# Experts' rows found by an inverted slot table, moved by indirect transfers beside the experts, and the layer-1 output projection moved on by one head group

### What is the reference?

```python
q, k = elu(x @ Wq.T + bq) + 1, elu(x @ Wk.T + bk) + 1
num = q @ (k.T @ v);  den = q @ k.sum(0) + 1e-6
x = x + (num / den) @ Wo.T
```

```python
topk_w, topk_idx = top_k(softmax(xf @ gate_w.T), 6)
flat_e = topk_idx.reshape(-1); order = argsort(flat_e)
pos = arange(T * 6) - offsets[flat_e[order]]
buf_tok = full((64, 64), T).at[flat_e[order], pos].set(order // 6, mode='drop')
gx = concat([xf, zeros])[buf_tok]                       # 64 x 64 x 256
g, u = split(einsum('ech,ehi->eci', gx, gate_up), 2)    # 2 x 96
eo = einsum('eci,eih->ech', silu(g) * u, down) * buf_w[..., None]
out = zeros.at[buf_tok].add(eo) + shared(xf)
```

### What was edited?

The experts' slot table is now made by slot instead of by token. The one-hot of the chosen expert (`hot1`, now bfloat16) is multiplied by the row number and by the pair number, the one-hot of the place (`at_slot`) is compared out, and 96 small products give for each slot whether it is used, its row and its pair. From these come `take_row` (which row of the stored normed tokens to gather) and `put_row` (where a slot's output goes, by token and rank). GpSimd gathers two blocks of 128 rows for each round and scatters two blocks of outputs, both beside the experts' products. The outputs are then loaded by plain transfers, one of 768 KB per tile of tokens, in a ring of four. The scatter target (6.3 MB instead of 4 MB) is zeroed in the first batch, after the context's loads instead of before. In the attention, the output projection of group `kh - 1` stands behind the denominators of group `kh`, on TensorE and on VectorE.

```diff
-BACK = 6
+BLOCKS = SLOTS // P
+PER_TILE = 16
+NOWHERE = PER_TILE * NT * P
...
-        eo = [carve([P, EG // 2, D]) for _ in range(2)]
+        eo = [carve([P, EG // 2, D]) for _ in range(RING)]
...
+        routed = carve([P, NT * K1, 3, E1], BF16)
+        hot1 = routed[:, :, 0, :].rearrange("p (i k) e -> p i k e", k=K1)
+        at_slot = carve([P, NT, K1, CAP], BF16)
+        hpos = kv_sum[:].rearrange("p c b e -> p (c b e)")[:, 0:NT * K1 * E1].rearrange("p (i k e) -> p i k e", k=K1, e=E1)
...
-        back = [carve([P, D]) for _ in range(BACK)]
-
-
-        gx_dram = nc.dram_tensor("gx_slots", [SLOTS, D], F32, kind="Internal").ap()
-        eo_dram = nc.dram_tensor("eo_slots", [SLOTS + 1, D], F32, kind="Internal").ap()
+        yb = [Carve(at_temporary)([P, K1, D])] + [carve([P, K1, D]) for _ in range(3)]
+
+
+        xn_dram = nc.dram_tensor("normed_rows", [TOK, D], F32, kind="Internal").ap()
+        y_dram = nc.dram_tensor("expert_rows", [NOWHERE, D], F32, kind="Internal").ap()
+        y_of_tile = y_dram.rearrange("(i v p) d -> i v p d", i=NT, p=P)
...
+            def outputs_of(kh):
+
+                for j in range(NT // 2):
+                    n = f"o {kh} {j}"
+                    bank = V.put(n)
+                    pe.wait_ge(V.emptied, V.room(n))
+                    pe.wait_ge(V.emptied, V.empty(f"n {kh} {2 * j + 1}"))
+                    for i in range(2):
+                        for h in range(G1):
+                            mm = nc.tensor.matmul(bank[:, i * D:(i + 1) * D], attnT[:, h, (2 * j + i) * P:(2 * j + i + 1) * P],
+                                                  w_o1[:, kh * G1 + h, :], start=(i == 0 and h == 0), stop=(h == G1 - 1), skip_group_check=True)
+                    mm.then_inc(V.filled, 1)
...
+                if kh >= 1:
+                    outputs_of(kh - 1)
...
                 spread(B // 2 - 1)
-                for j in range(NT // 2):
-                    n = f"o {kh} {j}"
-                    bank = V.put(n)
-                    pe.wait_ge(V.emptied, V.room(n))
-                    pe.wait_ge(V.emptied, V.empty(f"n {kh} {2 * j + 1}"))
-                    for i in range(2):
-                        for h in range(G1):
-                            mm = nc.tensor.matmul(bank[:, i * D:(i + 1) * D], attnT[:, h, (2 * j + i) * P:(2 * j + i + 1) * P],
-                                                  w_o1[:, kh * G1 + h, :], start=(i == 0 and h == 0), stop=(h == G1 - 1), skip_group_check=True)
-                    mm.then_inc(V.filled, 1)
+            outputs_of(KVH1 - 1)
...
+            bank = V.put("inverse")
+            pe.wait_ge(V.emptied, V.room("inverse"))
+            pe.wait_ge(onehots_ready, 1)
+            for n in range(NT * K1):
+                for u in range(2):
+                    mm = nc.tensor.matmul(bank[CAP * u:CAP * u + CAP, 0:3 * BLOCKS], at_slot[:, n // K1, n % K1, :], routed[:, n, :, u::2],
+                                          start=(n == 0), stop=(n == NT * K1 - 1), skip_group_check=True, tile_position=(0, CAP * u))
+            mm.then_inc(V.filled, 1)
...
-                    pe.wait_ge(gx_loaded[r], 16 * (it + 1))
+                    pe.wait_ge(gx_loaded[r], 32 * (it + 1))
...
-                    act.wait_ge(eo_stored[r % 2], 16 * (RING // 2 * it + r // 2 + 1))
-                    nc.scalar.copy(eo[r % 2].rearrange("p a d -> p (a d)"), psum[:, 4 + r % 2]).then_inc(eo_ready, 1)
-                    act.wait_ge(eo_ready, n + 1 + 2)
-                    rows_of = eo_dram[0:SLOTS, :].rearrange("(n a p) d -> n p a d", p=P, a=EG // 2)
-                    act.dma_start(rows_of[n], eo[r % 2]).then_inc(eo_stored[r % 2], 16)
+                    act.wait_ge(eo_free, n + 1)
+                    nc.scalar.copy(eo[r].rearrange("p a d -> p (a d)"), psum[:, 4 + r % 2]).then_inc(eo_ready, 1)
...
+                if kh >= 1:
+                    add_to_x(f"o {kh - 1}")
...
-                add_to_x(f"o {kh}")
+            add_to_x(f"o {KVH1 - 1}")
...
+            nc.vector.tensor_scalar(routed[:, :, 1, :], routed[:, :, 0, :], rowid[:], None, ALU.mult)
+            last = vsteps.mark(nc.vector.tensor_tensor(routed[:, :, 2, :], routed[:, :, 0, :],
+                                                       pairid[:].rearrange("p i k -> p (i k)").unsqueeze(2).to_broadcast([P, NT * K1, E1]), ALU.mult))
             bank = V.take("pos")
             dve.wait_ge(V.filled, V.full("pos"))
             pos = bank.rearrange("p (i e) -> p i e", e=E1)
             nc.vector.tensor_tensor(hpos, hot1, pos.unsqueeze(2).to_broadcast([P, NT, K1, E1]), ALU.mult).then_inc(V.emptied, 1)
             dve.wait_ge(V.emptied, V.empty("pos"))
             link(nc.vector.tensor_reduce(place, hpos, AX, ALU.add))
-            link(nc.vector.scalar_tensor_tensor(slot, atf1[:, :, 0:K1], float(CAP), place, ALU.mult, ALU.add))
-            link(nc.vector.tensor_scalar(over, place, float(CAP), None, ALU.is_ge))
-
-            link(nc.vector.scalar_tensor_tensor(to_slot, over, float(2 * SLOTS), slot, ALU.mult, ALU.add))
-
-            link(nc.vector.tensor_scalar(slot, slot, float(-SLOTS), None, ALU.add))
-            link(nc.vector.tensor_scalar(over, over, -1.0, 1.0, ALU.mult, ALU.add))
-            link(nc.vector.tensor_tensor(slot, slot, over, ALU.mult))
-            link(nc.vector.tensor_scalar(from_slot, slot, float(SLOTS), None, ALU.add))
+            nc.vector.tensor_tensor(at_slot, iota[:].unsqueeze(1).unsqueeze(1).to_broadcast([P, NT, K1, CAP]),
+                                    place.unsqueeze(3).to_broadcast([P, NT, K1, CAP]), ALU.is_equal).then_inc(onehots_ready, 1)
+
+            bank = V.take("inverse")
+            dve.wait_ge(V.filled, V.full("inverse"))
+            nc.vector.tensor_copy(source, bank[:, 0:3 * BLOCKS]).then_inc(V.emptied, 1)
+            dve.wait_ge(V.emptied, V.empty("inverse"))
+            used, row_of, pair_of = (source[:, k * BLOCKS:(k + 1) * BLOCKS] for k in range(3))
+            link(nc.vector.tensor_scalar(tile_of, pair_of, 1.0 / PER_TILE, None, ALU.mult))
+            link(nc.vector.tensor_copy(tile_at, tile_of))
+            link(nc.vector.scalar_tensor_tensor(take_row, tile_at, float(P), row_of, ALU.mult, ALU.add))
+            link(nc.vector.tensor_scalar(unused, used, float(-NOWHERE), float(NOWHERE), ALU.mult, ALU.add))
+            link(nc.vector.scalar_tensor_tensor(goes_to, pair_of, float(P), row_of, ALU.mult, ALU.add))
+            link(nc.vector.tensor_tensor(put_row, goes_to, unused, ALU.add))
...
-                    dve.wait_ge(back_ready[k % BACK], 16 * ((i * K1 + k) // BACK + 1))
+                    if k == 0:
+                        dve.wait_ge(y_loaded[i % 4], 16 * (i // 4 + 1))
                     if done:
                         dve.wait_ge(combined, done)
-                    nc.vector.scalar_tensor_tensor(x[:, i, :], back[k % BACK], best1[:, i, k:k + 1], x[:, i, :], ALU.mult,
+                    nc.vector.scalar_tensor_tensor(x[:, i, :], yb[i % 4][:, k, :], best1[:, i, k:k + 1], x[:, i, :], ALU.mult,
...
+            def take_rows(n):
+
+                for a in range(EG // 2):
+                    j = EG // 2 * n + a
+                    nc.gpsimd.indirect_dma_start(out=gx[n % RING][:, a, :], out_offset=None, in_=xn_dram,
+                                                 in_offset=bass.IndirectOffsetOnAxis(ap=take_row[:, j:j + 1], axis=0),
+                                                 bounds_check=TOK - 1, oob_is_err=False).then_inc(gx_loaded[n % RING], 16)
+
+            pool.wait_ge(zeroed, 16 * NT)
+            pool.wait_ge(rows_stored, 16)
             pool.wait_ge(slots_ready, 1)
-            for i in range(NT):
-                for k in range(K1):
-                    nc.gpsimd.indirect_dma_start(out=gx_dram, out_offset=bass.IndirectOffsetOnAxis(ap=to_slot[:, i, k:k + 1], axis=0),
-                                                 in_=xn[:, i, :], in_offset=None, bounds_check=SLOTS - 1,
-                                                 oob_is_err=False).then_inc(scattered, 16)
-            for r in range(2):
-                pool.wait_ge(eo_stored[r], 16 * (NG // 2 + 1))
-            for i in range(NT):
-                for k in range(K1):
-                    n = i * K1 + k
-                    if n >= BACK:
-                        pool.wait_ge(combined, n - BACK + 1)
-                    nc.gpsimd.indirect_dma_start(out=back[n % BACK], out_offset=None, in_=eo_dram,
-                                                 in_offset=bass.IndirectOffsetOnAxis(ap=from_slot[:, i, k:k + 1], axis=0),
-                                                 bounds_check=SLOTS, oob_is_err=False).then_inc(back_ready[n % BACK], 16)
+            for n in range(RING):
+                take_rows(n)
+            for n in range(NG):
+                pool.wait_ge(eo_ready, n + 1 + 2)
+                for a in range(EG // 2):
+                    j = EG // 2 * n + a
```

(79 more changed lines are left out.)

### Where does the old version spend its time?

The page is one execution under the profiler, slowest core; times in us unless marked ns, Lnnn a source line. Parts: engine busy times, 40 slices in busy tenths (PEclk is TensorE's granted clock), DMA queues, the critical chain, the costliest instruction groups (busy, mean ns, idle before and its releaser), DMA issues.

```text
span 2249.7 us, 37488 instructions
## 1 busy us (share of the span) xinstructions
PE 1908.2 (85%) x12790; PEld 1411.6 (63%) x12790; DVE 1331.0 (59%) x2515; ACT 782.1 (35%) x1411; POOL 805.3 (36%) x574
## 2 busy tenths in 40 slices
PE   5999999999999999999999998677976999950850
PEld 3777777777777777777777776435445666630740
DVE  5676766677677677677677676585146555560013
ACT  3445445445444444444444443021101222200210
POOL 3445445444454444553544543160010000026026
PEclk9999999999999999999999998888987999975875
DMA  6011111101011011011011001100020000032844
GB/s 232 20 41 38 38 40 40 47 30 58 29 38 50 29 48 40 29 48 40 29 48 40 29 11 42 45 1 1 0 94 1 1 1 1 1 106 74 255 149 105
DMA packets 51387, 110.54 MB, mean 49 GB/s; under 512 B 9463, under 2 KB 24412, under 8 KB 50702
## 3 DMA queue, kind: packets, MB, share of 16 engines
q1 hardware_dynamic: 42382, 95.38, 13.0%
q0 software_dynamic: 4608, 10.37, 1.8%
q10 hardware_dynamic: 4352, 4.20, 0.6%
HBM read 96.42 MB, written 15.73 MB: 50 GB/s over the span
## 4 chain that ended last, share of the span: by engine, by line
PE 68%; DVE 12%; issue 9%; POOL 5%; ACT 3%; DMA 2%; DVEq 0%; ACTq 0%; POOLq 0%; SPq 0%
PE psum L678 8%; PE psum L654 7%; PE psum L558 6%; PE psum L559 5%; PE psum L560 5%; PE psum L519 5%; PE psum L672 4%; PE psum L602 4%; PE psum L649 4%; PE psum L999 2%; DVE arena L1427 2%; PE psum L1063 2%; PE psum L865 2%; POOL gx_slots L2012 2%; DVE keys_parts L1466 2%
## 5 line engine op out<-in xcount | busy, mean ns | idle before, releaser
L1982 POOL TENSOR_TENSOR arena<-arena 128x1024 f32<-128x1024 f32 x144 | 348.1, 2417 | 167.9 <-ACT arena L1170 167.4
L1427 DVE TENSOR_REDUCE arena<-psum 128x1 f32<-128x512 f32 x400 | 270.1, 686 | 152.5 <-PE psum L602 146.4
L654 PE MATMUL psum<-q_hi,keys_parts 128*128 128x256 f32 (+1 forms) x832 | 291.7, 374 | 0.0
L1170 ACT ACTIVATE arena<-psum 128x512 f32<-128x512 f32 (+1 forms) x416 | 240.4, 595 | 127.4 <-PE psum L654 101.2
L1157 ACT ACTIVATE arena<-arena 128x256 f32<-128x256 f32 (+1 forms) x209 | 87.3, 418 | 523.9 <-DVE arena L1484 523.9
L678 PE MATMUL psum<-arena 128*128 128x256 f32 (+1 forms) x832 | 235.2, 405 | 0.0
L654 PE MATMUL psum<-q_lo,keys_parts 128*128 128x256 f32 (+1 forms) x832 | 213.6, 279 | 0.0
L602 PE MATMUL psum<-keys_parts,q_max 128*128 128x512 f32 (+1 forms) x528 | 198.3, 406 | 2.9 <-DVE arena L1427 2.6
L1971 POOL TENSOR_TENSOR arena<-arena 128x256 f32<-128x256 f32 (+1 forms) x176 | 129.2, 734 | 197.0 <-DVE arena L1489 194.8
L1466 DVE TENSOR_TENSOR keys_parts<-arena,keys_parts 64x512 fp32r<-64x512 f32 (+1 forms) x272 | 155.1, 570 | 67.7 <-ACT keys_parts L1120 63.7
L558 PE MATMUL psum<-w_hi,ctx_hi 128*128 128x512 f32 (+1 forms) x418 | 187.3, 448 | 3.0 <-ACT keys_parts L1120 3.0
(11 more groups left out here) (276 smaller groups left out, 3504.3 us busy)
## 6 DMA issues: line engine op xcount, KB each, us to landing
arena<-in_ctxT SPq DMA_DIRECT2D x48, 512.0 KB, 4.4
arena<-in_ctx SPq DMA_DIRECT2D x48, 512.0 KB, 3.6
arena<-in_w_gu SPq DMA_DIRECT2D x16, 768.0 KB, 8.4
arena<-in_w_dn SPq DMA_DIRECT2D x16, 384.0 KB, 7.1
gx_slots<-zeros SPq DMA_DIRECT2D x1, 4096.0 KB
arena<-gx_slots SPq DMA_DIRECT2D x16, 256.0 KB, 5.3
eo_slots<-arena ACTq DMA_DIRECT2D x16, 256.0 KB, 7.3
arena<-in_w_q SPq DMA_DIRECT2D x1, 2048.0 KB, 8.0
```

The lines of the kernel that those rows point to most:

```text
L654: mm = nc.tensor.matmul(sbank[0:n, c, g * 4 * S:(g + 1) * 4 * S], keys_parts[:, 2 * c + g, t * P:t * P + n], part[:, 2 * c + g].rearrange( ...
L1170: nc.scalar.activation(PT[t % 2][0:n, c], sbank[0:n, c], ACT.Exp).then_inc(s["exp_done"], 1)
L1427: ins = nc.vector.tensor_reduce(maxq[:, u:u + 1, q], bank[:, 0:n], AX, ALU.max)
L1982: nc.gpsimd.tensor_tensor(accP[0:n], accP[0:n], PT[t % 2][0:n], ALU.add).then_inc(s["acc_done"], 1)
```

### How fast was the old version?

| what | value |
|---|---|
| median of three runs | 2259.34 us |
| the profiled execution | 2251.41 us, span 2249.7 us, granted clock 0.913 |
| PE, DVE, ACT, POOL busy | 1908.2, 1331.0, 782.1, 805.3 us |
| the layer-1 attention's last group, by the chain | 1912.18 to 1968.11 us |
| the last table for the scatters (`from_slot`), VectorE | 2010.04 us |
| 48 scatters, issued by GpSimd | from 2011.31 us |
| first product of an expert round | 2076.70 us |
| last output store, the last of 16 rounds | 2175.35 us |
| from 2000 to 2050 us | PE busy 9.90, clock 0.58, 67 GB/s |
| from 2100 to 2150 us | PE busy 41.65, clock 0.83, 268 GB/s |
| from 2200 to 2250 us | PE busy 0.00, DVE 16.25, POOL 31.74, clock 0.50 |

### What was predicted before the run?

Pace set by TensorE in layer-1 attention, GpSimd's one-by-one indirect transfers, the experts' transfers, then GpSimd again. Savings 16 + 42 + 7 + 33 = 98 us of 2259.34 give about 2162 us, range 2142 to 2192.

### Did it help?

Run time went down by 3.8%.

The changed kernel takes 2169.19 us, the median of four runs (2168.20 to 2172.26), against 2257.16 us for the kernel before (four runs; the 2259.34 us further up were the median of three of them): a ratio of 0.9622 with an interval of 0.9586 to 0.9658, 88 us less. The profiled execution has a span of 2166.9 us, 82.8 less than 2249.7.

The account below looks back on a forecast made before the run.

Parts of the forecast that it names:

- the four terms: Savings forecast along the kernel: attention 16 us, before the experts 42, expert rounds 7, end 33; together 98 us.
- the rounds: 16 expert rounds: four GpSimd transfers a round, 5.1 us, beside nearly the same bytes; 92 us instead of 99, 7 less.
- the attention: Layer-1 attention: previous group's output product fills TensorE's 6.1 us reciprocal wait in three of four groups; about 16 us less.
- the front: Before the experts: 18 us of new chain replaces 48 scatters and the reload; about 26 us instead of 68, 42 saved.
- the end: After the experts: scatters and landing 5, loads 7, 48 additions 26, output 3; 41 us instead of 74, 33 saved.
- The strongest rival of the forecast: Expert rounds: GpSimd's in-order landing waits make 12.3 us instead of 6.2, about 2262 us; within 0.5% 0.02, slower 0.02.
- the other three terms: The forecast savings outside the expert rounds: attention 16 us, before the experts 42, end 33.

### Why the forecast held in total, and which steps missed

The forecast was 2162 us, with a range of 2142 to 2192; the kernel takes 2169.19 us. Right were the direction, the range and the mechanism of the terms before and behind the experts. The small error of the total owes something to chance. Against the two traces the four terms were off by 15 us together (98 forecast, 82.8 measured): the rounds by 19 and the attention by 4 one way, the front by 5 and the end by 2 the other. And the traced run of the kernel before, 2251.41 us, was 8 us faster than the median from which the forecast took its 98 us off.

**The main cause.** The change takes off the path 96 indirect transfers that GpSimd issued one by one: 48 scatters that all had to land before the first expert round, and 48 gathers behind the last. In their place it issues 64, nearly all beside the shared expert's product and the rounds. Before, they were issued 1.28 to 1.30 us apart, and nearly all stood in the chain. Of the 82.8 us between the two traces, 47.4 came from the front (the experts begin 61.2 us after the attention instead of 108.6) and 35.4 from the end (41.0 us behind the last product instead of 76.4); 12.0 came from the attention, and 12.0 were lost in the rounds. With the new front and the old store and gather at the end the kernel took 2196.99 us, against 2172.90 us for the changed one beside it and 2254.32 us for the kernel before. So front and attention together were worth 57 us there, slower rounds included, of which the attention, moved alone, gave 13.1. The new end gave another 24, net of what its scatters cost in the rounds.

**Before the experts: 42 us forecast, 47.4 measured.** The mechanism was right: the new chain of one-hot products replaces 48 issues. Behind the 96 matmuls it ran through the shared expert's product, which the forecast had named as possible, and took 9.2 us to the first round where 7.6 had been put. Two sizes were too high. The 96 matmuls, priced at up to 8 us, took 4.05 us. One of the two products by a number, priced like a 3.35 us reduction, took 1.01 us in the timeline (0.93 in the chain); it reads and writes bfloat16 and multiplies by one value for each partition. The other, whose second operand is a float32 tensor, took 3.35 us as priced. The Trainium skill, "VectorE: DVE Perf Modes", section "The perf-mode tier table", puts `tensor_scalar` on bfloat16 in SBUF at the fourfold rate and float32 `tensor_tensor` at the single one. The trace agrees in kind: 1.01 against 3.35 us for the same 3,072 elements, 3.3 times.

**The end: 33 us forecast, 35.4 measured**, in the order forecast: scatters landing, one load (4.79 us, put at 7), then 48 additions at 0.50 us (26.3 us in all, put at 26). The forecast counted from the last store, two microseconds behind the last product; the size is right either way.

**The attention: 16 us forecast, 12.0 measured.** The forecast put the previous group's output product into a gap of TensorE in three of four groups. It did fill the 6.1 us in which TensorE waited for the reciprocal. With this part alone the kernel took 2241.22 us, 13.1 us less than the kernel before beside it (ratio 0.9939). The term was too high because it took nearly the whole gap three times. From one group's start to the next, the three later groups gained 5.4 (57.55 to 52.11), 3.8 (57.52 to 53.76) and 3.8 us (55.93 to 52.12, without the last output product, which now stands behind), and the attention began 1.0 us later. In the second of them the denominators took 3.03 us instead of 1.93 and the output product 14.55 instead of 14.01, and the last group of before had already been 1.6 us shorter than its neighbours.

**The rounds: the step that failed. 7 us less forecast, 12.0 more measured.** The forecast set a round's four transfers, 5.1 us of GpSimd's time, beside the 6.2 us that a round took, and saw that they fit. They do: GpSimd was idle for up to 9.6 us at a time. What it left out is what each transfer waits for in GpSimd's fixed order. The gather for round n + 4 needs only a buffer that is free long before, but its place is behind round n's scatters, which need that round's outputs. For the second pass of four rounds it was issued at 2033.37, 12 us after GpSimd had run dry, and landed late among the weight loads, and TensorE stood for 4.90 and 3.13 us at the head of the pass. A second cost follows: after these stalls the 32 products of a round took 5.07 us, at a granted clock of 0.50 (1.2 GHz), instead of 2.69 at 1.00 (2.4 GHz). With each gather issued one round further ahead, before GpSimd waits for a round's outputs, and nothing else changed, the kernel took 2147.53 us against 2172.90 beside it. In the profiles the rounds took 88.6 us against 108.6, and TensorE's waits for gathered rows 4.7 us against 23.1, while all gate and up products together took 55.7 us against 58.8. The waits were thus most of the 20 us, and the clock the smaller part. So the forecast's 92 us was within reach, and the order of issue kept the kernel from it. That also rules out that the bytes of a round need the time it took: the transfer engines were busy for 0.72 of a pass in the changed kernel and for 0.86 to 0.92 when the gathers came earlier. The landing of a gather stayed as slow (4.0 us in the median, then 4.6); what the earlier issue does is hide it. With the old store and gather at the end, where the new gathers stand behind no scatter, TensorE never waited for gathered rows either.

How far the rounds are longer than the old ones is less sure than that they could be 20 us shorter. Old rounds took 96.6 and 103.8 us in two profiles, the new ones 108.6 and 117.5: 12 to 14 us more each time, with 7 to 9 us between profiles of the same code.

The strongest rival of the forecast, that waits for the scatters' landing would double a round, did not occur: GpSimd waited for a landing 0.9 us in all. The wait that did cost was the one for outputs. The price set on that rival, about 2262 us, was also a little low by its own terms: 16 rounds of 12.3 us are 98 us more than before, against 91 us from the other three terms, which makes about 2266 us.

### What carries over to other kernels?

An engine that issues transfers has a program order, and a transfer with early inputs placed behind one with late inputs inherits its wait; compare for each the time at which its buffer is free with the time at which it is issued, not only the sum of the issue times with the round. When all of a stage's indirect transfers stand between two barriers, turning the table around (which row for each slot, instead of which slot for each row) lets the first round start after two of them and takes the rest beside the work. And a stall of a few microseconds at the head of a pass may cost as much again in products at half the clock: behind a stall of 9.10 us, with the old end, the pass's four groups of 32 products took 10.1 us more than at 2.69 us each.

### What did the runs show of the hardware?

- An indirect transfer of 128 rows of 1 KB cost GpSimd 0.98 + 0.30 us (up to 1.05 + 0.31 beside the rounds), for scatters and gathers alike. The last scatter, with the weights all loaded, landed 2.42 us after its issue; a gather amid weight loads took 7.50 us, and the gathers issued between 2030 and 2048 us took 7.0 us in the median, against 4.0 over all rounds. The Trainium skill, "DMA: Bandwidth & Descriptors", section "Issuing engines are not separate DMA queues", says that transfers started by ScalarE, SyncE or GpSimd run on the same 16 engines and interleave. The trace agrees: GpSimd's gathers landed later while loads that SyncE had issued kept the engines busy (a DMA share of 1.01, full within the rounding, from 2035.74 to 2043.41).
- 96 small bfloat16 matmuls (64 weight columns, 96 moving) took 4.05 us, 42 ns each (4.05 / 96), about as much as three indirect transfers; the forecast allowed them twice that.
- The rounds differ from run to run by themselves: in the changed kernel's second profile they took 117.5 us instead of 108.6, with two of the four passes at 5.07 us or more for 32 products throughout, and its runs spread over 11 us on that chip.
